# Loads of the first head issued by ScalarE, and the latent stage written without loops

**Profile.** One profiled execution on the slowest core, in us unless ns is written; L12 is line 12 of the kernel. 1 busy time (PEld: TensorE's weight loads), 2 busy tenths in 40 slices (PEclk: granted clock), 3 DMA queues, 4 the chain that ended last, 5 costly groups with the idle time before them and its releaser, 6 DMA issues. The chain is left out here.

```text
span 894.8 us, 13881 instructions
## 1 busy us (share of the span) xinstructions
PE 838.1 (94%) x4510; PEld 604.6 (68%) x4510; DVE 649.5 (73%) x1752; ACT 555.8 (62%) x1010; POOL 661.2 (74%) x512
## 2 busy tenths in 40 slices
PE   5857999999999999999999999999978999999994
PEld 4434767667677676676766766767656777877773
DVE  7957677777777777777777777777764777777764
ACT  2531767666666665576666666666645777777783
POOL 3630999899898898998989989889962344444432
PEclk9975999999999999999999999999999999999997
DMA  5578230430403303223043041231001011100011
GB/s 148 177 220 256 100 89 1 106 69 21 92 30 75 90 17 90 48 59 90 1 106 78 13 103 30 65 90 48 1 0 48 24 36 36 36 13 34 26 36 49
DMA packets 25766, 59.23 MB, mean 66 GB/s; under 512 B 4704, under 2 KB 13920, under 8 KB 22368
## 3 DMA queue, kind: packets, MB, share of 16 engines
q1 hardware_dynamic: 25696, 58.35, 24.0%
HBM read 37.32 MB, written 14.20 MB: 58 GB/s over the span
## 5 line engine op out<-in xcount | busy, mean ns | idle before, releaser
L744 POOL TENSOR_TENSOR rest<-prob 128x896 f16<-128x896 f32 (+2 forms) x315 | 505.0, 1634 | 57.4 <-ACT prob L845 57.4
L845 ACT ACTIVATE prob<-s_t 128x512 f32<-128x512 f32 (+1 forms) x576 | 302.6, 573 | 175.6 <-PE s_t L1002 91.6
L892 DVE TENSOR_REDUCE mpart<-s_max 128x1 f32<-128x512 f32 x384 | 261.2, 690 | 105.0 <-PE s_max L988 101.5
L988 PE MATMUL s_max<-ks,qs 96*128 96x512 f32 (+3 forms) x640 | 281.6, 449 | 4.9 <-DVEq L880 4.7
L1043 PE MATMUL acc<-prob,vs 128*99 128x512 bf16 (+3 forms) x640 | 224.4, 356 | 3.5 <-ACT qs L829 1.8
L1045 PE MATMUL acc<-rest,vs 128*99 128x512 f16 (+3 forms) x640 | 214.2, 346 | 0.0
L1002 PE MATMUL s_t<-qs,ks 128*128 128x512 f32 (+3 forms) x640 | 200.8, 386 | 0.0
L888 DVE CUSTOM_DVE_ANT_0 s_max<-s_max,mask_q 128x128 f32<-128x128 f32 (+3 forms) x256 | 125.9, 497 | 33.2 <-PE s_max L988 32.0
L988 PEld LDWEIGHTS s_max<-ks,qs 96*128 96x128 f32 x640 | 124.5, 196 | 29.1 <-issue 4.9
L1002 PEld LDWEIGHTS s_t<-qs,ks 128*128 128x128 f32 x640 | 121.3, 195 | 9.9 <-ACT prob L845 0.4
L1043 PEld LDWEIGHTS acc<-prob,vs 128*99 128x99 bf16 x640 | 80.0, 125 | 44.4 <-issue 8.7
(11 more groups left out here) (136 smaller groups left out, 988.7 us busy)
## 6 DMA issues: line engine op xcount, KB each, us to landing
ks<-k_parts SPq DMA_DIRECT2D x48, 256.0 KB, 6.3
qs<-q_parts SPq DMA_DIRECT2D x46, 256.0 KB, 4.2
vs<-v_parts SPq DMA_DIRECT2D x16, 396.0 KB, 4.8
ql<-y_lat SPq DMA_DIRECT2D x12, 512.0 KB, 2.9
q_parts<-qh SPq DMA_DIRECT2D x16, 256.0 KB, 2.2
q_parts<-ql SPq DMA_DIRECT2D x2, 2048.0 KB, 15.2
ffn_w_raw<-in_ffn_w SPq DMA_DIRECT2D x8, 352.0 KB, 3.0
out<-f_res SPq DMA_DIRECT2D x8, 256.0 KB, 2.3
```

Of the source, the lines that this page charges most:

```text
L744: eng.tensor_tensor(rest[n][:, 0:width], prob[n][:, 0:width], prob[n][:, :].bitcast(BF16)[:, 1::2][:, 0:width], ALU.subtract).then_inc(don ...
L845: act.activation(prob[k % NP_BUF][:, at:at + width], s_t[n % ST_BANKS][:, 0:width], ACT.Exp, scale=ESCALE).then_inc(exp_done, 1)
L892: dve.reduce_max(found, scores, AX.X).then_inc(max_done, 1)
L988: pe.matmul(bank[:, 0:width], qs[e][0:SROWS, q:q + P], ks[e][0:SROWS, c * GT:c * GT + width], start=True, stop=True).then_inc(smax_ready, 1)
```

**Old kernel.**

| | us |
|---|---|
| median of 3 runs | 895.27 (895.24 to 897.98) |
| the profiled execution | 896.67, its span 894.8 |
| TensorE busy | 838.1 (94%) |
| GpSimd busy | 661.2 (74%) |
| VectorE busy | 649.5 (73%) |
| ScalarE busy | 555.8 (62%) |
| start of ScalarE's copy `kh` of groups 0 to 7 | 19.19, 23.33, 28.96, 34.29, 38.83, 44.23, 57.66, 61.03 |

**Reference program.**

```python
def attention(x, wq, wk_down, wv_down, wk_up, wv_up, wo):   # 8 heads, 2 KV heads, latents of 32
    q = (x @ wq).reshape(B, T, 2, 4, 128)
    k = einsum('bkhl,ld->bkhd', (x @ wk_down).reshape(B, T, 2, 32), wk_up)
    v = einsum('bkhl,ld->bkhd', (x @ wv_down).reshape(B, T, 2, 32), wv_up)
    scores = einsum('bqhrd,bkhd->bhrqk', q, k) * 128 ** -0.5
    probs = softmax(where(causal, scores, lowest))
    y = einsum('bhrqk,bkhd->bqhrd', probs, v)
    return y.reshape(B, T, 1024) @ wo

x = x + layernorm(attention(layernorm(x), ...))
h = silu(tlin(u, w1)) * tlin(u, w2)          # u = layernorm(x); tlin: matmul with ternary weights, scaled
h = gelu(tlin(gelu(tlin(h, h1)), h2))        # 512 wide
return x + layernorm(tlin(h, w3))
```

**Patch.** ScalarE issues the seven loads, ahead of its first copy of group 5 (`QG + 1`), behind its wait for the buffer of that group and a wait for the query low parts of groups 0 to 3. SyncE no longer waits for the stores of the first batch and issues nothing but stores. The loops of all five engines in this stage are written out, and the steps for groups past the last are left out: on VectorE `moments` and `normalise`, on GpSimd `rstd_of`, on ScalarE `xnT_out`, on TensorE `turn`. The functions `load_qk` and `load_v` are unchanged.

```diff
--- before.py
+++ after.py
@@ -370,26 +370,17 @@
                 load_x(sp, 1)
                 for n, s in (("s1", s1), ("s2", s2), ("sh1", sh1), ("sh2", sh2), ("s3", s3)):
                     sp.dma_start(W[n][:, :], s).then_inc(ffn_loaded, 16)
-                for e in range(BATCH):
-                    with sp.Fori(e * QG // 2, (e + 1) * QG // 2) as i:
-                        for u in range(2):
-                            tok = ds(sp.snap((2 * i + u) * GT), GT)
-                            tiles = ds(sp.snap((2 * i + u) * TPG), TPG)
-                            sp.wait_ge(lo_ready, 3 * (2 * i + u + 2))
-                            for c in range(KV):
-                                sp.dma_start(q_dram[0, c * P:(c + 1) * P, tok], qh[u][:, c, :].bitcast(F32))\
-                                  .then_inc(stored[u], 16)
-                            sp.dma_start(k_dram[0, :, tok], kh[u][:, :].bitcast(F32)).then_inc(stored[u], 16)
-                            sp.dma_start(k_dram[1, :, tok], kl[u][:, :].bitcast(F32)).then_inc(stored[u], 16)
-                            sp.wait_ge(v_ready, 2 * i + u + 1)
-                            sp.dma_start(v_dram[:, :, tiles, :], vp[u][:, :, :, :]).then_inc(stored[u], 16)
-                    if e == 0:
-
-                        for u in range(2):
-                            sp.wait_ge(stored[u], STORES * 16 * (QG // 2 + 1))
-                        sp.wait_ge(lo_ready, 3 * (QG + 1))
-                        load_qk(sp, A, q_dram, k_dram, 0, 0)
-                        load_v(sp, A, v_dram, 0, 0)
+                for j in range(GROUPS):
+                    u = j % 2
+                    tok = slice(j * GT, (j + 1) * GT)
+                    sp.wait_ge(lo_ready, 3 * (j + 2))
+                    for c in range(KV):
+                        sp.dma_start(q_dram[0, c * P:(c + 1) * P, tok], qh[u][:, c, :].bitcast(F32))\
+                          .then_inc(stored[u], 16)
+                    sp.dma_start(k_dram[0, :, tok], kh[u][:, :].bitcast(F32)).then_inc(stored[u], 16)
+                    sp.dma_start(k_dram[1, :, tok], kl[u][:, :].bitcast(F32)).then_inc(stored[u], 16)
+                    sp.wait_ge(v_ready, j + 1)
+                    sp.dma_start(v_dram[:, :, j * TPG:(j + 1) * TPG, :], vp[u][:, :, :, :]).then_inc(stored[u], 16)
                 sp.wait_ge(ffn_loaded, 16 * 5)
 
             @block.gpsimd
@@ -426,10 +417,11 @@
 
                 rstd_of(0, 0)
                 rstd_of(1, 1)
-                with pool.Fori(0, GROUPS // 2) as i:
+                for i in range(GROUPS // 2):
                     for u in range(2):
                         j = 2 * i + u
-                        rstd_of(j + 2, u)
+                        if j + 2 < GROUPS:
+                            rstd_of(j + 2, u)
 
                         pool.wait_ge(vf_ready, 1 + j + 1)
                         v = vf[u][:, :, :, :]
@@ -452,13 +444,18 @@
                     act.activation(xnT[u][:, :], psT[u][:, :], ACT.Copy).then_inc(xnT_ready, 1)
 
                 xnT_out(0, 0)
-                with act.Fori(0, GROUPS // 2) as i:
+                for i in range(GROUPS // 2):
                     for u in range(2):
                         j = 2 * i + u
                         act.wait_ge(stored[u], STORES * 16 * (i + 1))
+                        if j == QG + 1:
+                            act.wait_ge(lo_ready, 3 * (QG + 1))
+                            load_qk(act, A, q_dram, k_dram, 0, 0)
+                            load_v(act, A, v_dram, 0, 0)
                         act.wait_ge(proj_ready, 4 * j + 1)
                         act.activation(kh[u][:, :], psK[0:KV * LAT, :], ACT.Copy).then_inc(hi_ready, 1)
-                        xnT_out(j + 1, 1 - u)
+                        if j + 1 < GROUPS:
+                            xnT_out(j + 1, 1 - u)
                         for c in range(KV):
                             act.wait_ge(proj_ready, 4 * j + 2 + c)
                             act.activation(qh[u][:, c, :], psQ[c][:, :], ACT.Copy).then_inc(hi_ready, 1)
@@ -518,10 +515,11 @@
                 for j in range(2):
                     normalise(j, j)
                 dve.wait_ge(x_loaded[1], 16)
-                with dve.Fori(0, GROUPS // 2) as i:
+                for i in range(GROUPS // 2):
                     for u in range(2):
                         j = 2 * i + u
-                        moments(j + 2, u)
+                        if j + 2 < GROUPS:
+                            moments(j + 2, u)
                         dve.wait_ge(hi_ready, 3 * j + 1)
                         dve.tensor_tensor(kl[u][:, :], psK[0:KV * LAT, :], kh[u][:, :].bitcast(F32), ALU.subtract)\
                            .then_inc(lo_ready, 1)
@@ -529,7 +527,7 @@
                             dve.wait_ge(hi_ready, 3 * j + 2 + c)
                             dve.tensor_tensor(A["ql"][c][:, ds(j * GT, GT)], psQ[c][:, :], qh[u][:, c, :].bitcast(F32),
                                               ALU.subtract).then_inc(lo_ready, 1)
-                            if c == 0:
+                            if c == 0 and j + 2 < GROUPS:
                                 dve.wait_ge(t_ready, j + 1)
                                 normalise(j + 2, u)
 
@@ -556,7 +554,7 @@
                     last.then_inc(t_ready, 1)
 
                 turn(0, 0)
-                with pe.Fori(0, GROUPS // 2) as i:
+                for i in range(GROUPS // 2):
                     for u in range(2):
                         j = 2 * i + u
                         pe.wait_ge(xnT_ready, j + 1)
@@ -564,7 +562,8 @@
                         pe.wait_ge(lo_ready, 3 * j + 1)
                         pe.matmul(psK[0:KV * LAT, :], wkd_sb[:, :], xnT[u][:, :], start=True, stop=True)\
                           .then_inc(proj_ready, 1)
-                        turn(j + 1, 1 - u)
+                        if j + 1 < GROUPS:
+                            turn(j + 1, 1 - u)
                         for c in range(KV):
                             pe.wait_ge(lo_ready, 3 * j + 2 + c)
                             pe.matmul(psQ[c][:, :], q_w[:, c, :], xnT[u][:, :], start=True, stop=True)\
```

**After the run.** Run time stayed within half a per cent, down by 0.3%.

The changed kernel takes 893.15 us (median of 7 runs, 892.78 to 894.27); the kernel before, run beside it, takes 896.73 us. The ratio is given as 0.997 with a 95% interval of 0.9959 to 0.9982, a gain of 1.6 to 3.7 us: the kernel is faster, by 3.6 us in the medians, where 8.6 us were forecast, and its time lies above the predicted range.

What follows compares the result with a forecast made beforehand. The path was taken to run through the latent stage, 28 score chunks ahead of the first exponential, then GpSimd: 895.3 - 7.1 (earlier first score matmul) - 1.5 (better clock) = about 886.7 us, range 882.5 to 892.

Steps and rivals of the forecast that it cites:

- what is gained at the end of the stage is kept: After the latent stage: an earlier start of GpSimd's first remainder (90.47 us) lasts to the end, GpSimd being busy without gap.
- group 4's stores leave ahead of the loads: Latent stage: group 4's stores can leave at about 44.0 us, ahead of the seven loads, instead of at 48.47.
- the last group and its stores take about 7.5 us: End of latent stage: without absent groups' steps and at full TensorE clock, about 7.5 us, first score matmul near 65.7.
- that this wait was worth 3 us at group 7: Latent stage: group 7 needs group 5's stores, issued near 52 to 55 us, and begins near 58 instead of 61.0.
- counter-case: Latent stage: hole only moves, stores land behind loads, clock falls, unrolled stage waits for instructions; 8.6 us lost, about 898.
- the price of issuing on ScalarE: Latent stage: ScalarE pays about 3.9 us for issuing the loads; group 5's first copy moves from 44.2 to about 48.1.
- full clock a condition for the last group: End of latent stage: the last group's 7.5 us holds if TensorE keeps full clock (granted 0.62 from 58 to 72).
- 1.5 us from a better clock ahead of the first remainder: From first score matmul to GpSimd's first remainder: 17.6 us at half clock, shortened by about 1.5 us by better clock.

**Why the prediction was wrong.**

**The outcome and its main cause.** The kernel gained 3.6 us (896.73 to 893.15), and most of the gain comes from the steps left out for groups past the last, not from the moved loads, which show none clear of the noise. With the loops written out throughout, the first score matmul of the attention stands at

| | steps kept | steps left out |
|---|---|---|
| loads by SyncE, old place | 72.06 us (kernel 896.03) | 69.59 us (894.3) |
| loads by ScalarE | 71.44 us (896.26) | 69.50 us (893.15) |

and at 72.84 us in the kernel before (the positions are of one trace each). By these traces the 3.34 us part into 0.78 for writing out, 2.47 for the steps, and 0.09 for the move, in which two effects cancel: with the loads on ScalarE group 7 opened 0.73 us later (62.29 against 61.56), and its queries took 1.98 us instead of 2.81, at a higher granted clock (0.91 against 0.61 from 60 to 64 us). The times bear out the middle one: the ratios to the kernel before are 1.0008 (0.9996 to 1.0021) and 0.9999 (0.9987 to 1.0012) with the steps kept, and 0.9976 (0.9958 to 0.9994) and 0.997 (0.9959 to 0.9982) with them left out, loads by SyncE first in each pair. Leaving the steps out is worth 0.29 to 0.32%, about 2.6 to 2.9 us; writing the loops out shows nothing, and the placement of the loads nothing clear of the noise, with room for 1 to 2 us. The steps cost because they stood in the queues of TensorE and VectorE ahead of work of group 7: put back into the changed kernel, they moved the last low part from 64.78 to 67.14 us, and the stores that end the stage wait for it.

**Right: what is gained at the end of the stage is kept.** The first score matmul came 3.34 us earlier, GpSimd's first remainder 3.35 us, and the time fell by 3.6 us. GpSimd isn't busy without a gap behind that, as the forecast had it: it idles for 1.25 us ahead of a remainder at 127.97 us in the kernel before.

**Right: group 4's stores leave ahead of the loads.** They did, at 45.01 instead of 48.47 us, and the wait ahead of group 6 fell from 10.31 to 1.12 us.

**Right: the last group and its stores take about 7.5 us.** From group 7's opening to the first score matmul it took 7.21 us, where it had been 11.81. The forecast had both reasons: the steps left out, and TensorE at full clock, which it kept for this group's queries (1.98 us, 3.62 before). It put no term of its own to the steps, though they made most of the net gain. The trace of before showed their place: group 7's queries started at 62.93 us behind the turn of a ninth group (62.02), and the last low part at 67.30, behind a normalising of 1.11 us.

**Wrong: that this wait was worth 3 us at group 7 (forecast to open near 58 us instead of 61.0).** This is the step that failed. Group 7 opened at 62.29 us, 4.3 us behind the forecast, and that is more than the 3.8 us by which the first score matmul missed it (69.50 against 65.7). It opened between 61.0 and 62.3 us wherever the whole loads stood: 61.03 in the kernel before, 61.56 with the loads of the changed kernel back at the old place, 62.29 with SyncE issuing them behind group 4's stores. The order of issue moves the hole; it doesn't shorten what fills it. In that last kernel ScalarE had no stall and groups 5 and 6 opened 5.6 and 4.0 us earlier than in the changed one, and then ScalarE waited 8.54 us for group 5's stores, which stood behind the loads, with the DMA engines busy 0.99 of the time from 52 to 60 us. With a quarter of the bytes in the same seven transfers groups 6 and 7 waited for no store, and group 7 opened at 59.91 us, then held by TensorE at half clock. So two limits lie close together in the changed kernel: its own group 7 waited for TensorE's keys, and with TensorE's clock kept up (below) for a store, at 61.92 us. The forecast's own counter-case, a hole that only moves, stores behind the loads and a falling clock, described this well; its further point, that the written-out stage would wait for its own instructions, doesn't show in the times (896.03 against 895.65 us), and neither does its 898 us.

The Trainium skill, "DMA: Bandwidth & Descriptors", section "Rules for kernel authors", says that spreading transfers over SyncE, ScalarE and GpSimd brings no bandwidth, as all use the same 16 engines, and only saves issue time. The traces agree on the bandwidth: from 44 to 58 us the DMA engines moved 252 GB/s with two issuing engines and 266 GB/s with one. On the issue time they don't: SyncE was spared its 3.9 us, and ScalarE paid 6.2.

**Wrong: the price of issuing on ScalarE (3.9 us forecast, taken from SyncE).** It took 6.2 us, from 44.84 to 51.05: three of the issues took 3.95 us, where SyncE had taken 1.96 for the same three, while SyncE was issuing group 4's stores at the same time (one of them took 1.84 us, against 0.60 for group 3's). With a quarter of the bytes the three took 2.44 us. So part of the price follows the bytes. Busy DMA engines alone don't raise it: with SyncE issuing the loads behind group 4's stores, and no other engine issuing, the seven took 3.90 us with these engines busy throughout (share 1.04 from 48 to 52 us). Group 5 opened at 51.10 instead of the forecast 48.1 us.

**Not priced: the fall of TensorE's clock one group earlier.** The forecast made the full clock a condition for the last group and had no term for group 6. TensorE was idle for 4.91 us behind ScalarE's stall, and the granted clock was 0.50, the lower of its two levels (1.2 GHz), from 52 to 60 us: group 6's queries took 3.62 instead of 1.88 us. With 22 idle matmuls in that hole the clock stayed at 1.00, the queries took 1.88 us, the first score matmul came at 68.04 us and the kernel took 891.62 us, 1.5 us less. With the clock kept, the keys also took 1.07 us instead of 1.94. The Trainium skill, "TensorE: Matmul & The Clock Gate", section "HAM oscillation — how this bites in real kernels", tells of the like: a TensorE that waits for transfers falls to half rate and pays in the matmuls that follow. The trace agrees with its 3.62 against 1.88 us, though here TensorE waited for ScalarE.

**Wrong: 1.5 us from a better clock ahead of the first remainder.** TensorE was idle for 4.55 us at the end of the stage (4.72 before) and ran the scores at clock 0.50, as before (0.50 from 72 to 84 us in both). From the first score matmul to the first remainder it took 17.62 us, before 17.63: nothing.

**Still open.** The 2.3 us that the changed kernel's loads cost ScalarE beyond SyncE's price weren't split between its own queue and the stores beside it. Which of the steps left out carries most of the gain wasn't tried, nor a kernel with both SyncE's loads behind group 4's stores and TensorE's hole filled. Whether a full clock would shorten the scores ahead of the first exponential wasn't tried.

**What to carry to other kernels.**

Where a loop runs steps ahead for groups that don't exist, look at what stands behind them in each engine's queue in the last round: their busy time was small here (VectorE 649.5 to 645.1 us), and yet leaving them out brought the first score matmul 1.9 to 2.5 us forward. A long wait for a buffer behind a block of transfers wasn't removed here by issuing the block elsewhere (10.31 us ahead of group 6 became 8.54 us ahead of group 7): ask first whether the DMA engines are busy for all of it, and if so, move fewer bytes or move them to a stretch where these engines are idle. And before an engine that computes is given the issuing, count that all its work, and all that waits for it, stands still meanwhile, TensorE's clock with it.

**What the runs showed of the hardware that was not expected.**

- The same seven transfers took 3.94 us to issue on SyncE (44.17 to 48.11) and 6.2 us on ScalarE while SyncE was issuing too; SyncE's own issue at that moment took 1.84 us instead of 0.60. With a quarter of the bytes ScalarE needed 4.6 us (44.86 to 49.46). SyncE alone needed 3.90 us (48.32 to 52.22) for the whole ones behind group 4's stores, with the DMA engines busy all the while.
- Behind 4.91 us in which TensorE was idle, its next matmul ran at half rate (1.94 us for the keys instead of 1.07), and the matmuls were back at full rate at 61.12 us. In the kernel with the hole filled the same matmul took 1.07 us.
- Idle matmuls made the kernel faster: 22 of them, 5.13 us of TensorE, took the kernel from 893.15 to 891.62 us.
